# First stage of a 16-item transformer kernel: per-head rows of queries, keys and cross queries through HBM instead of selection matmuls

## The diff under test

The high and low parts of the queries and keys, the convolved queries and the cross queries are stored to a new HBM tensor `rows_dram` by one DMA each, and `spread` loads them back with four DMAs per destination, one for each of the four rows of a channel. `spreads` and `rows_of_heads` and their PSUM banks go. The four copies of a channel now lie beside each other in the partitions, and the host's constants for the low rows and the cross keys follow that order. The order of the units in a step and the bank plan are new on every engine; some units of one item move to the next step (`project`, `transpose_x2`, `cross_pairs` 1, `cross_values`, `maxima` "b" 0 to 3). The orders of ScalarE and GpSimd, which follow TensorE's, the bank plan and the declarations are left out below.

```diff
@@ first stage, TensorE
-                def spreads(b, name, source, parts, t, half):
-                    u = UA[name, b]
-                    taken(pe, b, source)
-                    wait_free(pe, u)
-                    for k, g in enumerate(half):
-                        for low in (0, 1):
-                            last = mm(bank(u)[:, S * k:S * k + S], spread[:, t, low, g, :], parts(b)[:, low, :],
-                                      start=(low == 0), stop=(low == 1))
-                    done(last, filled, u)
                 def maxima(b, t, i):
                     u = UA[f"{t}m{i}", b]
                     if i == 0:
-                        taken(pe, b, *{"a": ("q0", "q1", "k0", "k1"), "b": ("s0", "s1")}[t])
+                        if t == "a":
+                            pe.wait_ge(q_loaded[b % 2], 64 * (b // 2 + 1))
+                            pe.wait_ge(k_loaded[b % 3], 64 * (b // 3 + 1))
+                        else:
+                            pe.wait_ge(conv_loaded[b % 2], 64 * (b // 2 + 1))
                     wait_free(pe, u)
                     r, q, key = double(u), scored(t, b), keys[b % 3]
                     jp = i % 2
                 def cross_maxima(b, i):
...
                 def cross_maxima(b, i):
                     u = UA[f"xm{i}", b]
-                    taken(pe, b, "x0", "x1")
+                    if i == 0:
+                        pe.wait_ge(xq_loaded[b % 2], 64 * (b // 2 + 1))
+                        taken(pe, b, "xqkv")
                     wait_free(pe, u)
                     for g in range(G):
...
                 for s in range(STEPS_A):
                     b0, b1, b2, b3 = (s - lag for lag in range(4))
                     on(b0, transpose_x)
-                    on(b1, maxima, "b", 4)
+                    on(b2, project)
                     on(b0, keys_values)
                     on(b0, queries)
+                    on(b3, cross_pairs, 1)
+                    on(b1, maxima, "b", 0)
+                    on(b1, maxima, "b", 1)
+                    on(b2, transpose_x2)
+                    on(b1, maxima, "b", 2)
+                    on(b1, maxima, "b", 3)
                     on(b2, cross_projections)
+                    on(b1, maxima, "b", 4)
                     on(b1, maxima, "b", 5)
-                    on(b0, spreads, "q0", "qc", q_parts, 0, (0, 1))
-                    on(b3, cross_outputs)
-                    on(b0, spreads, "q1", "qc", q_parts, 0, (2, 3))
-                    on(b0, spreads, "k0", "kv", k_parts, 1, (0, 1))
-                    on(b0, spreads, "k1", "kv", k_parts, 1, (2, 3))
+                    on(b3, cross_values)
                     on(b1, negmax, "b")
-                    on(b2, spreads, "x0", "xqkv", cross_parts, 0, (0, 1))
                     on(b0, maxima, "a", 0)
                     on(b1, pairs, "b", 0)
                     on(b0, maxima, "a", 1)
                     on(b1, pairs, "b", 1)
                     on(b0, maxima, "a", 2)
+                    on(b0, maxima, "a", 3)
                     on(b1, pairs, "b", 2)
-                    on(b0, maxima, "a", 3)
+                    on(b0, maxima, "a", 4)
                     on(b1, pairs, "b", 3)
-                    on(b0, maxima, "a", 4)
-                    on(b2, spreads, "x1", "xqkv", cross_parts, 0, (2, 3))
                     on(b0, maxima, "a", 5)
-                    on(b3, cross_transpose_outputs)
+                    on(b3, cross_outputs)
+                    on(b2, cross_maxima, 0)
                     on(b1, values, "b", 0)
-                    on(b1, pairs, "b", 4)
                     on(b0, negmax, "a")
-                    on(b2, cross_maxima, 0)
                     on(b1, values, "b", 1)
                     on(b0, pairs, "a", 0)
+                    on(b2, cross_maxima, 1)
                     on(b0, pairs, "a", 1)
+                    on(b3, cross_transpose_outputs)
                     on(b0, pairs, "a", 2)
-                    on(b3, cross_project)
                     on(b0, pairs, "a", 3)
-                    on(b1, pairs, "b", 5)
                     on(b0, pairs, "a", 4)
                     on(b0, values, "a", 0)
+                    on(b2, cross_negmax)
                     on(b0, pairs, "a", 5)
                     on(b0, pairs, "a", 6)
                     on(b0, values, "a", 1)
-                    on(b2, cross_maxima, 1)
+                    on(b3, cross_project)
                     on(b0, pairs, "a", 7)
-                    on(b1, pairs, "b", 6)
-                    on(b2, cross_negmax)
-                    on(b1, pairs, "b", 7)
+                    on(b1, pairs, "b", 4)
+                    on(b1, pairs, "b", 5)
                     on(b0, values, "a", 2)
                     on(b0, values, "a", 3)
-                    on(b1, values, "b", 2)
-                    on(b1, values, "b", 3)
+                    on(b1, pairs, "b", 6)
+                    on(b1, pairs, "b", 7)
                     on(b0, outputs, "a", 0)
                     on(b0, outputs, "a", 1)
+                    on(b1, values, "b", 2)
+                    on(b0, transpose_outputs, "a")
+                    on(b1, values, "b", 3)
+                    on(b0, convolved)
                     on(b1, outputs, "b", 0)
                     on(b1, outputs, "b", 1)
-                    on(b0, transpose_outputs, "a")
                     on(b2, cross_pairs, 0)
-                    on(b0, convolved)
                     on(b1, transpose_outputs, "b")
-                    on(b2, cross_pairs, 1)
-                    on(b1, project)
-                    on(b0, spreads, "s0", "cv", conv_parts, 0, (0, 1))
-                    on(b0, spreads, "s1", "cv", conv_parts, 0, (2, 3))
-                    on(b2, cross_values)
-                    on(b0, maxima, "b", 0)
-                    on(b0, maxima, "b", 1)
-                    on(b0, maxima, "b", 2)
-                    on(b0, maxima, "b", 3)
-                    on(b1, transpose_x2)
@@ ScalarE
                 def highs(b):
-                    kept(eng, b, "k1", 2)
+                    if b >= 2:
+                        eng.wait_ge(qk_stored, 16 * (b - 1))
                     for t, (name, bias) in enumerate((("qc", "bq0"), ("kv", "bk0"))):
                         wait_filled(eng, UA[name, b])
                         act(hl[b % 2][:, t, 0, :], bank(UA[name, b])[:, 0:S], ACT.Identity,
                             bias=c1(bias)).then_inc(high_done[0], 1)
                 def conv_high(b):
-                    kept(eng, b, "s1", 2)
+                    if b >= 2:
+                        eng.wait_ge(conv_stored, 16 * (b - 1))
                     wait_filled(eng, UA["cv", b])
                     act(hl2[b % 2][:, 0, :], bank(UA["cv", b])[:, 0:S], ACT.Identity, bias=c1("convb")).then_inc(conv_done, 1)
                 def cross_highs(b):
                     u = UA["xqkv", b]
-                    kept(eng, b, "x1", 1)
+                    if b >= 1:
+                        eng.wait_ge(xq_stored, 16 * b)
                     kept(eng, b, "xp1", 2)
                     wait_filled(eng, u)
                     act(hlx[:, 0, :], bank(u)[:, 0:S], ACT.Identity, bias=c1("bxq")).then_inc(high_done[1], 1)
                     act(ksx[b % 2], bank(u)[:, S:S + SC], ACT.Identity, bias=bks[:, 0:1]).then_inc(high_done[1], 1)
-                def rows_of_heads(b, name, dst, half, reader, copies):
-                    u = UA[name, b]
-                    kept(eng, b, reader, copies)
-                    wait_filled(eng, u)
-                    done(act(dst(b)[:, half[0]:half[0] + 2, :], three(bank(u), 2), ACT.Identity), evac, u)
...
@@ VectorE
                 for s in range(STEPS_A):
                     b0, b1, b2, b3 = (s - lag for lag in range(4))
+                    on(b2, residual, 0, "o1", xb)
+                    on(b0, lows_values)
+                    on(b1, maxima, "b", 0)
+                    on(b1, maxima, "b", 1)
                     on(b1, maxima, "b", 2)
                     on(b1, maxima, "b", 3)
                     on(b1, maxima, "b", 4)
-                    on(b0, lows_values)
                     on(b1, maxima, "b", 5)
                     on(b2, cross_lows_values)
-                    on(b3, cross_normalise)
                     on(b0, maxima, "a", 0)
                     on(b0, maxima, "a", 1)
                     on(b0, maxima, "a", 2)
                     on(b0, maxima, "a", 4)
                     on(b0, maxima, "a", 5)
                     on(b2, cross_maxima, 0)
+                    on(b3, cross_normalise)
+                    on(b2, cross_maxima, 1)
                     on(b3, residual, 1, "o3", xb2)
-                    on(b2, cross_maxima, 1)
                     on(b0, normalise, "a", 0)
                     on(b0, normalise, "a", 1)
+                    on(b3, amax)
+                    on(b0, conv_low)
                     on(b1, normalise, "b", 0)
                     on(b1, normalise, "b", 1)
```

(111 more changed lines are left out.)

## What the kernel has to compute

```python
def attn(x, Wqkv_w, Wqkv_b, conv_w, conv_b, out_w, out_b):   # 16 heads of 8, causal
    q, k, v = split_heads(x @ Wqkv_w.T + Wqkv_b)
    ctx = causal_attn(q, k, v)
    conv_out = conv1d(ctx.T, conv_w, padding=1) + conv_b      # 3 taps along the positions
    ctx2 = causal_attn(split_heads(conv_out.T), k, v)         # the same keys and values
    return ctx2 @ out_w.T + out_b

def xattn(x, adj, Wq, bq, Wk, bk, Wv, bv, Wo, bo):            # 64 context rows, 4 groups
    q, k, v = heads(x @ Wq + bq), groups(adj @ Wk + bk), groups(adj @ Wv + bv)
    weight = softmax(einsum('bhtd,bgvd->bhtv', q, k) / sqrt(8))
    return einsum('bhtv,bgvd->bhtd', weight, v) @ Wo + bo

x = layernorm(x + attn(x, ...))
x = layernorm(x + xattn(x, ctx, ...))
# then: quantised feed-forward, Mamba block, decoder layer, expert feed-forward
```

## Baseline

| | |
|---|---|
| median of 3 runs | 2339.63 us (2339.09 to 2343.51) |
| the profiled execution | 2343.33 us, span 2341.5 us |
| PE busy | 1821.1 us, 78% |
| VectorE (DVE) busy | 1468.4 us, 63% |
| ScalarE (ACT) busy | 1301.7 us, 56% |
| GpSimd (POOL) busy | 1169.6 us, 50% |
| chain that ended last | PE 32%, DVE 12%, ACT 10%, issue 6%, POOL 4%, DMA 0% |

### One profiled run, no edit

One profiled execution on the slowest core, in us unless ns is written; L12 is line 12 of the kernel. 1 busy time (PEld: TensorE's weight loads), 2 busy tenths in 40 slices (PEclk: granted clock), 3 DMA queues, 4 the chain that ended last, 5 costly groups with the idle time before them and its releaser, 6 DMA issues.

```text
span 2341.5 us, 41962 instructions
## 1 busy us (share of the span) xinstructions
PE 1821.1 (78%) x15403; PEld 998.2 (43%) x15403; DVE 1468.4 (63%) x2422; ACT 1301.7 (56%) x2517; POOL 1169.6 (50%) x1411
## 2 busy tenths in 40 slices
PE   4799999999984224668788888888888888988864
PEld 1455555555542112323343444345344434534343
DVE  3365656565642636776776877787787778767321
ACT  1467676767652225344556565666656566665432
POOL 0224342424330734533366677667767766776234
PEclk9799999999985557788889998889999998989876
DMA  2000000000002422211221112122111212210000
GB/s 79 1 3 3 3 3 3 3 3 3 3 2 86 172 86 95 86 59 56 68 69 61 64 63 71 49 68 72 62 64 63 71 49 69 69 55 22 4 3 7
DMA packets 39736, 109.52 MB, mean 47 GB/s; under 512 B 4464, under 2 KB 13296, under 8 KB 39024
## 3 DMA queue, kind: packets, MB, share of 16 engines
q1 hardware_dynamic: 39536, 106.84, 13.4%
HBM read 91.62 MB, written 15.20 MB: 46 GB/s over the span
## 4 chain that ended last, share of the span: by engine, by line
PE 32%; DVE 12%; ACT 10%; issue 6%; POOL 4%; DMA 0%; ACTq 0%; DVEq 0%; POOLq 0%
PE banks L1472 8%; DVE hs L2074 4%; PE banks L442 4%; PE banks L1433 2%; PE banks L1684 2%; PE banks L1550 2%; PE banks L1522 2%; ACT dA L1786 2%; DVE x_all L2082 2%; POOL nmr L2222 1%; PE banks L1552 1%; POOL rstd L2224 1%; DVE hin L2042 1%; PE banks L1528 1%; PE banks L1508 1%
## 5 line engine op out<-in xcount | busy, mean ns | idle before, releaser
L1472 PE MATMUL banks<-x_all,weights 128*128 128x512 f32 x512 | 302.5, 722 | 81.4 <-DVE x_all L2082 81.4
L2276 POOL TENSOR_TENSOR x_all<-bc,ug 128x1024 f32<-128x1024 f32 x128 | 323.7, 2533 | 74.2 <-DVE x_all L2082 73.8
L2074 DVE TENSOR_TENSOR_SCAN hs<-dA,x_all 128x1024 f32<-128x1024 f32 x128 | 323.9, 2531 | 18.1 <-ACT dA L1786 9.4
L2222 POOL TENSOR_SCALAR nmr<-mv 128x2 f32<-128x2 f32 x128 | 128.7, 1005 | 351.1 <-DVE mv L2014 348.4
L1078 DVE TENSOR_REDUCE mxn<-banks 128x4 bf16<-128x1024 f32 (+1 forms) x192 | 221.9, 1217 | 56.1 <-PE banks L648 54.8
L1786 ACT ACTIVATE dA<-step,aneg 128x255 f32<-128x255 f32 x512 | 216.3, 496 | 12.8 <-DVE hs L2074 12.5
L1163 POOL TENSOR_SCALAR_AFFINE_SELECT bc<-bc 128x512 f32<-128x512 f32 x128 | 81.7, 638 | 280.1 <-ACT bc L941 277.1
L2135 DVE TENSOR_REDUCE mxn<-banks 128x4 bf16<-128x1024 f32 x128 | 154.0, 1219 | 90.7 <-PE banks L1528 90.7
L1472 PEld LDWEIGHTS banks<-x_all,weights 128*128 128x128 f32 x512 | 105.4, 225 | 185.5 <-DVE x_all L2082 92.2
L2082 DVE TENSOR_TENSOR x_all<-hs,bc 128x1024 f32<-128x1024 f32 x128 | 173.5, 1355 | 13.9 <-DVE hs L2074 0.9
L2224 POOL TENSOR_TENSOR rstd<-ve,mhalf 128x2 f32<-128x2 f32 x128 | 155.7, 1216 | 10.7
(11 more groups left out here) (316 smaller groups left out, 4255.1 us busy)
## 6 DMA issues: line engine op xcount, KB each, us to landing
bc<-bc_dram SPq DMA_DIRECT2D x128, 512.0 KB, 3.7
h_dram<-bc SPq DMA_DIRECT2D x16, 384.0 KB, 2.3
hin<-h_dram SPq DMA_DIRECT2D x16, 384.0 KB, 3.1
weights<-in_pack_dram SPq DMA_DIRECT2D x1, 4169.0 KB, 12.6
mask_dram<-biases SPq DMA_DIRECT2D x16, 256.0 KB, 2.6
biases<-mask_dram SPq DMA_DIRECT2D x16, 256.0 KB, 2.7
pT<-in_ff_rows_dram SPq DMA_DIRECT2D x1, 2048.0 KB, 9.6
x_dram<-x_all SPq DMA_DIRECT2D x1, 2048.0 KB, 14.2
```

The source lines that it names most:

```text
L1472: last = mm(three(bank(u), 2), ident, pr[:, g % 2, :, n, :], start=(c == 0 and n == 0), stop=(c == CHUNKS - 1 and n == 1), skip_group_chec ...
L2074: nc.vector.tensor_tensor_scan(hs[:, g % HS, :], dA[:, g % 2, :, :, :].rearrange("p e n s -> p (e n s)"), bx[:, g % 2, :], 0.0, ALU.mult, ...
L2222: gts(nmr8[k][:, :], mv8[k][:, :, 0], -1.0, None, ALU.mult)
L2276: gtt(bx[:, g % 2, :].rearrange("p (e n s) -> p e n s", e=2, n=2), bc[:, g % SLOTS, 0:2, :].unsqueeze(1).broadcast_to([128, 2, 2, S]), ug[ ...
```

## A guess before measuring

TensorE was taken to bound the first stage. From 2339.6 us, 74 us of matmuls went off, 15 us for fill and drain and 15 us for other waits came on, stated as about 2286 us, range 2262 to 2322 us.

## On the chip

The edit cost 4.0% of the run time.

The changed kernel takes 2436.64 us (median of 4 runs, 2413.75 to 2448.98) against 2341.57 us (2339.09 to 2344.02): a ratio of 1.0397, 95% interval 1.0361 to 1.0434. It is slower by 95 us. The ratios leave out an execution over 1.5% above the fastest of its kernel; there is one, 2456.24 us, in the run of the new order alone.

The account below looks back on a forecast made before the run.

Parts of the forecast that it names:

- What sets the time: First stage: TensorE sets the time, busy 57.13 of 60 us at a granted clock of 1.00.
- The work removed: First stage: 512 selection matmuls of 0.144 us each leave TensorE, worth about 74 us.
- Most steps hide the exchange: Steps of the first stage: the new order hides most exchanges, each about 5 us, perhaps 7 us.
- Other waits give back 15 us: Steady steps: VectorE's six maxima in a row and bank turns give back about a fifth of 74 us.
- Fill and drain, 15 us: First two and last two steps: an exchange exposed three or four times, each some 4 us dearer, about 15 us.
- The sum itself: Whole kernel: 2339.6 - 74 + 15 + 15, given as about 2286 us.
- The way to the slower side: Slow queue exposes some 6 us per item over 16 items, 96 against 74 us saved: 2362 us; chance slower 0.09.

Follow-up runs that it names:

- the exchanges in the old order: Order and bank plan of the kernel before, less the selection matmuls and their ScalarE copies, with all three exchanges through HBM: 2653.44 us, ratio 1.1341.

## Afterwards

### Why the prediction was wrong

**The main cause.** The change took TensorE work out of every step, but its new order and its exposed exchange let TensorE idle longer, and the idle stretches brought its granted clock from 1.00 down to 0.50 for part of nearly every step. Per step over ten full steps of the profiled executions:

| us per step | before | changed | changed, idle stretch filled | new order, no exchange through HBM | before, one idle stretch put in |
|---|---|---|---|---|---|
| step | 39.6 | 45.3 | 41.4 | 44.1 | 44.4 |
| TensorE busy | 37.6 | 39.3 | 35.5 (2.5 of it the filling) | 37.3 | 39.8 |
| TensorE idle | 2.1 | 6.1 | 5.9 | 6.8 | 4.6 |
| granted clock | 1.00 | 0.83 | 1.00 | 0.98 | 0.93 |

Without the filling the filled kernel's work is 35.5 - 2.5 = 33.0 us at full clock. So a step went 39.6 - 4.6 (work removed) + 6.3 (33.0 us of work stretched to 39.3 us by the clock) + 4.0 (more idle time) = 45.3 us, up to rounding. The clock is the largest term. It is not what a full clock would save, as at full clock TensorE meets waits on VectorE that the slow one hides. Filling the stretch with 12 superfluous matmuls per item took the time from 2436.6 to 2394.3 us. A stretch of 2.55 us per item put into the kernel before raised it from 2338.8 to 2425.5 us, twice the idle time itself. And the new order with the matmuls kept, and no exchange through HBM, took 2422.9 us.

The Trainium skill, "TensorE: Matmul & The Clock Gate", section "HAM oscillation — how this bites in real kernels", describes a kernel whose waits on DMA, some 3 to 5 us each, let the clock fall back to half rate again and again, so that the work after each wait starts slow. The trace agrees on the sequence: 1.00, the wait, then 0.50. Its waits were shorter, 1.43 us in the step shown of the changed kernel and 2.55 us in the kernel with the stretch put in.

**What sets the time: right, and not carried far enough.** The forecast was that TensorE is the limit of the first stage at a clock of 1.00. It was, and it is. But the sum used the 1.00 as a constant of the stage, though the row it came from was of a TensorE busy 57 of 60 us, and the change was to free time on it. This is the step that failed most: the clock fell to 0.83 in the full steps, 6.3 us each, and had no term.

**The work removed: right in size.** 74 us were forecast for 512 matmuls. In the ten full steps the 320 selection matmuls occupied TensorE for 44.9 us, which makes 72 us for 512.

**"Most steps hide the exchange": wrong for one of three.** The queries and keys are hidden in the changed kernel from the second item on, but for one wait of 1.1 us. The convolved queries are not: in the full steps TensorE waits for them 1.9 us per item, 3.1 us at most. The forecast had 5 us for an exchange; it takes 6.0 us from the store's issue to the last of four loads, because the strided loads of 64 KB take 0.6 us each to issue, one after another, behind a store of 1.8 us. The Trainium skill, "DMA: Bandwidth & Descriptors", section "Anatomy of one DMA — SWDGE (gpsimd) path", puts the fixed cost of a DMA on that path at about 2 us, most of it the confirmation that the data has landed. On the queue of SyncE here a store landed after 1.8 us and a load after 2.2 us, transfer included, which agrees in size; no row splits the time. With TensorE's wait for the convolved queries taken away (the second attention read the first one's queries), the kernel still took 2419.3 us: the queries' and keys' exchange was close behind, with waits up to 3.5 us.

**"Other waits give back 15 us": mis-sized.** TensorE's idle time grew by 4.0 us per full step, of which 1.9 us are the wait for the convolved queries. The other 2.1 us make about 34 us over 16 items, an estimate. With the convolved queries by matmul the kernel took 2395.1 us, and with the stretch filled 2394.3 us, so some 50 us of loss are left where the clock holds in the full steps. With the new order, the matmuls kept and no exchange, TensorE idled 4.7 us per step more than before, 1.8 us of it at places that the selection matmuls got in that run. There TensorE waits for VectorE's last reduction behind six maxima of the second attention in a row, and for the attention outputs ahead of their transposes. How much of the order's loss is due to which of its moves wasn't taken apart. There a full step at an unbroken clock of 1.00 took 43.3 us against 39.6 us before. In three of ten full steps the order also lowered the clock, so the exchange is not the only cause of that.

**Fill and drain, 15 us: mis-sized.** The forecast had an exchange exposed three or four times there. Outside the ten full steps TensorE waited 35 us for loads, 10.9 us of it at the first item, and the first item left 16 us later, the next two took 18 us longer and the last three 9 us. Half of the first item's delay isn't the exchange: with the new order and no trip through HBM it left 8 us later.

**The sum itself.** 2339.6 - 74 + 15 + 15 is 2295.6 and not 2286 us. The measured time lies far above either.

**The way to the slower side** was named with 6 us of exposed exchange per item, 96 us, ending at 2362 us. TensorE waited 55 us in all for loads, 35 us of it for the convolved queries, and the kernel was 75 us slower than the named end. Direction and place were right, the price was not: an idle microsecond was priced at one microsecond, and the order at nothing beyond the 15 us.

### What to carry to other kernels

When a change frees time on a TensorE that is busy 95% of a stage, price the idle stretches it opens, not only the work it removes: here one of some 2.5 us per step cost twice its length, as the matmuls behind it ran at half clock. A trip through HBM is a store, its landing, and the issue and landing of every load in a row; count the work that is left to hide it on the slowest path of the step, and see which trip comes next when one is hidden. A new order that makes room for such a trip should be timed by itself, since here it lost 3.3% by itself, about as much as the matmuls were worth. And compare pipelined kernels over the same full steps, since here the average over all 15 intervals, 42.4 us, understated a full step of 45.3 us.

### What the runs showed of the hardware

- In a stage in which TensorE is busy 375.5 of 396.2 us, an idle stretch of 2.55 us (one per some 38 us of work) was enough to bring the granted clock from 1.00 to 0.50 for some 10 us.
- With the new order alone, two waits of 1.02 and 0.73 us with 0.33 us of matmuls between them, and no load, were followed by 0.50 in one step. Seven of ten full steps with the same two waits, within 0.01 us, kept 1.00 throughout: such waits brought the clock down in some steps only.
- Some kernels whose clock falls now and then differ more from execution to execution: the changed kernel took 2413.75 us at a mean clock of 0.848 and 2448.98 us at 0.827, a spread of 1.5%, where the kernel before spread by 0.2 to 0.5%. Where the stretch was long in every step, the spread was 0.5% (2.55 us put in) and 0.4% (the exchanges in the old order).
- A load of 64 KB in rows of 512 bytes to every fourth partition takes SyncE's queue 0.60 us to issue, a store of 128 to 256 KB with whole rows 0.33 us.
